# V projection of the first head group moved behind q and k, and one softmax exp per head instead of one for two heads

## The chip, the cores and the metric

The kernel runs on 8 cores of one Trainium2 chip, the same program on each; core b works on batch element b and the cores exchange nothing. The metric is the device time of the slowest core in microseconds (us), lower is better. Engines: PE is TensorE, ACT is ScalarE, DVE is VectorE, POOL is GpSimd, SP is SyncE. Each runs its own instruction stream in order, and streams meet through semaphores.

## What is computed

One transformer-like layer on x of shape (8, 4096, 1024), with 16 heads of 64:

```python
xn = _layernorm(x, axis=-1)
s = _L0_attn_ref(xn, Wq, bq, Wk, bk, Wv, bv, Wo, bo)   # rope on q, k; causal softmax; output projection
g = _silu(_L0_ffn_ref(xn, w_gate, w_up, w_down))       # silu(gate) * up, then down
x = x + s * g
```

The attention scores are exp'ed without subtracting a maximum, and divided by their sum afterwards. The change touches only the v projection and the exp.

## The kernel before

Every instruction is recorded by `E(engine, function, after=tokens)` or `DMA(engine, ...)` into one list per engine and replayed in that order, so the order of the Python code is the order on each engine. `after` holds tokens of a semaphore per engine. A `Buf` remembers the tokens of its writers (`w`) and readers (`r`); `rd()` gives the writers, `wr()` both, `setw` replaces them, `addw` adds one. A wait for a token that is known to the engine is left out. PE never waits for itself; ACT and DVE can, and then wait for the completion of their own earlier instruction.

*Layernorm loop* (lines 340 to 394, 32 row tiles of 128 rows). SP loads a tile of x into one of three slots. DVE takes statistics (lines 352, 354, 356), ACT the square root (359), DVE the reciprocal and the bias (364, 367), ACT scales to bf16 (373), PE transposes the eight blocks into PSUM (381), and DVE copies them to `xnT` (389), the transposed input that stays on chip. Then `qkv_v_tile(0, rt)` computes V for this row tile and the four heads of groups 0 and 1: eight matmuls of 256 columns and one for the bias (307, 313) into C0 or C1 in turn, and two copies on ACT (324, 329) into `Vt2[0]` and `Vt2[1]`.

*Head groups* (g = 0 to 7, two heads each). `qkv_qk` computes q, then k: for each 1024 of the 4096 columns sixteen matmuls into two banks (426), bias on DVE (434), a swap of rotary halves by four DMAs on SP within on-chip memory, and three DVE operations (454, 458, 463). For g = 2, 4, 6 a block `qkv_v(g)` of 32 V tiles follows. Then POOL issues the weight loads of the next group and nine DMAs that convert ffn weights, and `attention(g)` runs.

*Attention.* For each `it` (eight blocks of 512 queries) the keys are cut into groups of up to three blocks of 128, the last group being the diagonal one. `step(k)` emits, on PE, the scores of head 0 for group k and of head 1 for group k-1, interleaved h0, h1, h0, h1, ..., each 64 rows deep on its own half of the array (569). Head 0 uses PSUM banks 0 to 2 of S6, head 1 banks 3 to 5. The exp follows on ACT: where both heads have a full group of 1536 columns, one exp of 3072 (589, "merged"); elsewhere one per head (603). The context matmuls (644) of head 0 for group k-1 and of head 1 for group k-2 come next on PE, before the scores of step k+1. At step 1 the normalisation of the block before is flushed (501, 507). Merged steps in it = 2 to 7: 1, 3, 4, 5, 7 and 8, that is 28 a group and 224 in all.

*Second part.* Output projection and ffn over eight blocks of 512 columns, from about 2610 us on. The change does not touch it.

Of the kernel before, what the change touches and what calls it, by code (L numbers as in the profile page):

```python
# [10 lines left out]
AF = mybir.ActivationFunctionType  # L11
# [8 lines left out]
NDC = D // 128  # L20
# [99 lines left out]
def build_program(S):  # L120
# [27 lines left out]
    with stack:  # L148
# [3 lines left out]
        xnT = sb("xnT", [128, max(NDC * S, 32256)], BF16)  # L152
# [9 lines left out]
        onesr = sb("onesr", [1, 128], BF16)  # L162
# [10 lines left out]
        bvs = rct.ap()[0:1, 1024:2048]  # L173
# [6 lines left out]
        Vt2 = [SCR.ap()[:, 2 * S + h * VT_HALF: 2 * S + (h + 1) * VT_HALF]  # L180
               for h in range(2)]
# [7 lines left out]
        wv_sl = SCR.ap()[:, base + 10240:base + 12288]  # L189
# [23 lines left out]
        C0 = pst("C0", [128, 512], F32)  # L213
        C1 = pst("C1", [128, 512], F32)
# [23 lines left out]
        b_xnT, b_ctxT = B(), B()  # L238
        b_Qg, b_Kg = B(), B()
        b_Vt2 = [B(), B()]  # L240
# [59 lines left out]
        t = DMA("pool", wvs_s, wv4[:, :, 1, :], rr(wv_l[1]))  # L300
        b_wv.addw(t)

        def qkv_v_tile(g, jt):
            reg = (C0 if jt % 2 == 0 else C1).ap()[:, 0:256]
            bank = b_C[jt % 2]
            for dc in range(NDC):
                E("pe", lambda te, j=jt, d=dc, r=reg: te.matmul(  # L307
                    r[:, :], xnT.ap()[:, d * S + j * 128: d * S + j * 128 + 128],
                    wv_sl[:, d * 256:(d + 1) * 256],
                    start=(d == 0), stop=False, skip_group_check=True),  # L310
                    after=b_xnT.rd() + b_wv.rd() + (bank.wr() if dc == 0 else ()),
                    signal=False)
            mmt = E("pe", lambda te, r=reg, g_=g: te.matmul(  # L313
                r[:, :], onesr.ap()[:, :], bvs[:, g_ * 128:(g_ + 2) * 128],
                start=False, stop=True, skip_group_check=True),
                after=(mem_tok, cs_tok), signal=True)
            bank.setw(mmt)
            b_wv.addr(mmt)
            dst0 = Vt2[0][:, jt * 130: jt * 130 + 130].rearrange(
                "p (b c) -> p b c", b=2, c=65)  # L320
            dst1 = Vt2[1][:, jt * 130: jt * 130 + 130].rearrange(
                "p (b c) -> p b c", b=2, c=65)
            srcv = reg.rearrange("p (h b c) -> p h b c", h=2, b=2, c=64)
            et = E("act", lambda sc, d_=dst0, s_=srcv: sc.activation(  # L324
                d_[:, :, 0:64], s_[:, 0, :, :], AF.Copy),
                after=(mmt,) + b_Vt2[0].wr(), signal=True)
            bank.addr(et)
            b_Vt2[0].addw(et)
            et = E("act", lambda sc, d_=dst1, s_=srcv: sc.activation(
                d_[:, :, 0:64], s_[:, 1, :, :], AF.Copy),  # L330
                after=(mmt,) + b_Vt2[1].wr(), signal=True)
            bank.addr(et)
            b_Vt2[1].addw(et)


        p0ps = [S6_bf[:, 0:1024], S6_bf[:, 1024:2048]]
        b_p0ps = [b_SAb[0], b_SAb[1]]
        xnT4 = xnT.ap()[:, 0:NDC * S].rearrange("p (a r c) -> p a r c", a=NDC, r=nRT, c=128)
# [1 line left out]
        for rt in range(nRT):  # L340
            sl = rt % 3
            sl2 = rt % 2
            q0 = rt % 2
            lnst_s = lnst.ap()[:, q0 * 12:(q0 + 1) * 12]
            lnag_s = lnag.ap()[:, q0 * 2:(q0 + 1) * 2]
            lnsq_s = lnsq.ap()[:, q0:q0 + 1]
            b_lnag_s = b_lnag[q0]
            b_lnsq_s = b_lnsq[q0]
            xt = DMA("sp", xq_sl[sl], xsl[sl][:, :], xin[rt * 128:(rt + 1) * 128, :],
                     after=b_xsl[sl].wr())  # L350
            b_xsl[sl].setw(xt)
            ts1 = E("dve", lambda v, s=sl, L=lnst_s: v.bn_stats(L[:, 0:6], xsl[s][:, 0:512]),
                    after=b_xsl[sl].rd(), signal=True)
            ts2 = E("dve", lambda v, s=sl, L=lnst_s: v.bn_stats(L[:, 6:12], xsl[s][:, 512:1024]),
                    after=b_xsl[sl].rd(), signal=True)
            agt = E("dve", lambda v, L=lnst_s, A=lnag_s: v.bn_aggr(A[:, :], L[:, :]),
                    after=(ts1, ts2) + b_lnag_s.wr(), signal=True)
            b_lnag_s.setw(agt)
            sqt = E("act", lambda sc, A=lnag_s, Q=lnsq_s: sc.activation(
                Q[:, :], A[:, 1:2], AF.Sqrt, bias=epsv.ap()[:, :]),  # L360
                    after=(agt, cs_tok, eps_tok) + b_lnsq_s.wr(), signal=True)
            b_lnag_s.addr(sqt)
            b_lnsq_s.setw(sqt)
            rct2 = E("dve", lambda v, r=rt, Q=lnsq_s: v.reciprocal(lnsc.ap()[:, r:r + 1], Q[:, :]),
                     after=(sqt,), signal=True)
            b_lnsq_s.addr(rct2)
            stt = E("dve", lambda v, r=rt, A=lnag_s: v.scalar_tensor_tensor(
                lnbi.ap()[:, r:r + 1], A[:, 0:1], -1.0,
                lnsc.ap()[:, r:r + 1], ALU.mult, ALU.mult),
                    after=(rct2,), signal=True)  # L370
            b_lnag_s.addr(stt)
            b_ln.addw(stt)
            xnbt = E("act", lambda sc, s=sl, s2=sl2, r=rt: sc.activation(
                xnb0[s2][:, :], xsl[s][:, :], AF.Identity,
                bias=lnbi.ap()[:, r:r + 1], scale=lnsc.ap()[:, r:r + 1]),
                after=(stt,) + b_xsl[sl].rd() + b_xnb0[sl2].wr(), signal=True)
            b_xsl[sl].addr(xnbt)
            b_xnb0[sl2].setw(xnbt)
            ptok = None
            for dc in range(NDC):  # L380
                ptok = E("pe", lambda te, s2=sl2, d=dc: te.transpose(
                    p0ps[s2][:, d * 128:(d + 1) * 128],
                    xnb0[s2][:, d * 128:(d + 1) * 128], idn.ap()[:, :]),
                    after=(cs_tok, xnbt) + (b_p0ps[sl2].wr() if dc == 0 else ()),
                    signal=True)
            b_xnb0[sl2].addr(ptok)
            b_p0ps[sl2].setw(ptok)
            psv = p0ps[sl2].rearrange("p (a c) -> p a c", a=NDC, c=128)
            ctok = E("dve", lambda v, r=rt, pv=psv: v.tensor_copy(  # L389
                xnT4[:, :, r, :], pv[:, :, :]),  # L390
                after=(ptok,), signal=True)
            b_p0ps[sl2].addr(ctok)
            b_xnT.addw(ctok)
            qkv_v_tile(0, rt)

        ndbg_e = [0]
        dbg_extra = []
# [70 lines left out]

        def qkv_v(g):
            for jt in range(nJT):  # L470
                qkv_v_tile(g, jt)

        sgrp = [0]
        cpar = [0]
# [43 lines left out]
        def attention(g):  # L518
# [6 lines left out]
            for it in range(nIT):  # L525
# [17 lines left out]
                def step(k):  # L543
# [35 lines left out]
                    for sp_ in specs:  # L579
                        h2, gk, grp, Sreg, b_Sb, klo, dep0, wtot, is_diag, stok = sp_  # L580
                        for bb in b_Sb:
                            bb.setw(stok)
                        b_Qg.addr(stok)
                        b_Kg.addr(stok)
                    merged = (len(specs) == 2 and specs[0][7] == 1536
                              and specs[1][7] == 1536 and not specs[0][8]
                              and not specs[1][8])
                    if merged:
                        etok = E("act", lambda sc, P_=Pb: sc.activation(  # L589
                            P_[:, 0:3072], S6.ap()[:, 0:3072], AF.Exp, scale=0.125),  # L590
# [90 lines left out]
        for g in range(NG):  # L681
            qkv_qk(g, "q")
            qkv_qk(g, "k")
            if g % 2 == 0 and g > 0:
                qkv_v(g)
            if g == 0:
                tq0 = early_dump("Qg0", Qg, [128, S], BF16)
                if tq0 is not None:
                    b_Qg.addr(tq0)
                tk0 = early_dump("Kg0", Kg, [128, S], BF16)  # L690
                if tk0 is not None:
                    b_Kg.addr(tk0)
                tv0 = early_dump("Vt0", Vt2[0][:, 0:VT_COLS], [128, VT_COLS], BF16)
                if tv0 is not None:
                    b_Vt2[0].addr(tv0)
            ptoks = None
            if g + 1 < NG:
                tq = DMA("pool", wqs_s, wq_sl.rearrange("p (a c) -> p a c", a=NDC, c=128),
                         rr(wq_l[g + 1]), after=b_wq.wr())
                tk = DMA("pool", wks_s, wk_sl.rearrange("p (a c) -> p a c", a=NDC, c=128),  # L700
                         rr(wk_l[g + 1]), after=b_wk.wr())
                ptoks = [tq, tk]
                if g % 2 == 1:
                    tv = DMA("pool", wvs_s, wv4[:, :, 0, :], rr(wv_l[g + 1]),
                             after=b_wv.wr())
                    tv2 = DMA("pool", wvs_s, wv4[:, :, 1, :], rr(wv_l[g + 2]),
                              after=b_wv.wr())
                    ptoks += [tv, tv2]
            emit_conversions(9 if g < NG - 1 else 100)
            attention(g)  # L710
            if ptoks:
                b_wq.setw(ptoks[0])
                b_wk.setw(ptoks[1])
                if len(ptoks) > 2:
                    b_wv.setw(ptoks[2])
                    b_wv.addw(ptoks[3])
# [363 lines left out]
```

How the kernel before makes its waits and increments, by code:

```python
            def body(engine, ops=ops):  # L109
                for fn, waits, incs in ops:
                    for sem, val in waits:
                        engine.wait_ge(sem, val)
                    ins = fn(engine)
                    for sem, n in incs:
                        ins.then_inc(sem, n)
```

## Time and profile before

| | us |
|---|---|
| median of 2 runs | 4220.99 (4216.7 to 4225.29) |
| the profiled execution | 4214.27 |
| its span, slowest core (5) | 4212.7 |
| the other cores' spans | 4187.9 to 4212.3 |
| layernorm loop with V of group 0 | to about 245 |
| q and k of group 0, until its first scores | about 245 to 320 |
| attention of group 0 | about 320 to 538 |
| eight groups | until about 2605 |

All numbers of the profile are of one execution. An engine's busy time is the sum of its instructions; PEld is the loading of weights into the array. Square brackets at the end of a timeline row give the engine's idle time ahead and what ended it. The shape of an operation is out<-in, partitions x elements.

### The profile page before, as it was taken

The page shows a single profiled execution, that of the slowest core. Times are in us where ns is not written, and L with a number is a line of the kernel's source. Part 1 is how long each engine was busy: PE and PEld are TensorE (multiplying, and loading weights), DVE is VectorE, ACT ScalarE, POOL GpSimd, SP SyncE. Part 2 cuts the span into 40 slices and gives each one's busy share as a digit, 9 for nine tenths or more (in the row PEclk, how much of TensorE's full clock was granted, in tenths as well). Part 3 has the DMA queues.
Part 4 walks back from the last instruction along what each step waited for, and adds up shares of the span by engine and source line. Part 5 has one row for each costly group of instructions (what it writes and reads, how often), then busy time and mean ns, then how long its engine had stood idle before and what let it go on. Part 6 is the DMA issues. An engine that isn't in the chain of part 4 may idle for free.

```text
span 4212.7 us, 38156 instructions; the slowest of 8 cores (4187.9 to 4212.7 us)
## 1 busy us (share of the span) xinstructions
PE 2871.5 (68%) x12800; PEld 1136.1 (27%) x12800; DVE 769.8 (18%) x1600; ACT 1492.9 (35%) x1475; POOL 82.3 (2%) x117
## 2 busy tenths in 40 slices
PE   3446656676656676656766664778786969787887
PEld 2221121231211231211321211333242423333332
DVE  2331031121131221221210310111111111111111
ACT  2206616526526446356266265211111111111111
POOL 0000010000010000000000000000000000000000
PEclk9987878888868888968978777899899989999999
DMA  4231040030040020020300002334342434333333
GB/s 106 75 48 10 1 53 0 5 44 1 6 47 0 17 32 0 20 33 0 70 1 1 20 0 54 91 100 139 94 145 93 146 104 129 113 121 116 114 120 105
DMA packets 221228, 250.06 MB, mean 59 GB/s; under 512 B 101584, under 2 KB 150736, under 8 KB 220400
## 3 DMA queue, kind: packets, MB, share of 16 engines
q10 hardware_dynamic: 110592, 151.04, 11.8%
q0 software_dynamic: 84336, 29.45, 6.4%
q1 hardware_dynamic: 26112, 67.13, 5.2%
q8 instruction: 109, 1.79, 0.2%
q14 instruction: 79, 0.65, 0.1%
HBM read 241.25 MB, written 35.65 MB: 66 GB/s over the span
## 4 chain that ended last, share of the span: by engine, by line
PE 44%; ACT 24%; DMA 12%; DVE 8%; issue 7%; SPq 3%; ACTq 1%; DVEq 0%; POOL 0%; POOLq 0%
ACT SCR L589 11%; PE S L569 9%; ACT SCR L603 8%; PE S L848 8%; PE S L860 7%; DMA SCR<-wsc 6%; PE C L307 4%; PE C L644 4%; DMA SCR<-SCR 4%; PE S L829 3%; SPq L99 3%; PE S L801 2%; PE S L918 2%; ACT rct L491 1%; DVE SCR L434 1%
## 5 line engine op out<-in xcount | busy, mean ns | idle before, releaser
L569 PE MATMUL S<-SCR 64*128 64x512 bf16 (+3 forms) x2304 | 449.3, 438 | 610.9 <-ACT SCR L589 265.4
L589 ACT ACTIVATE SCR<-S 128x3072 bf16<-128x3072 f32 x224 | 611.8, 2731 | 307.3 <-PE S L569 307.3
L644 PE MATMUL C<-SCR 128*128 128x512 bf16 (+3 forms) x2304 | 637.2, 417 | 107.7 <-DVE SCR L618 57.4
L603 ACT ACTIVATE SCR<-S 128x1536 bf16<-128x1536 f32 (+3 forms) x320 | 381.5, 1195 | 437.4 <-PE S L569 427.3
L848 PE MATMUL S<-xnT,SCR 128*128 128x512 bf16 x1536 | 382.4, 394 | 9.7 <-DMA SCR<-wsc 8.1
L569 PEld LDWEIGHTS S<-SCR 64*128 64x128 bf16 x2304 | 130.6, 102 | 927.0 <-issue 891.0
L870 ACT ACTIVATE xnT<-S 128x512 bf16<-128x512 f32 x192 | 114.7, 597 | 741.9 <-DMA SCR<-wsc 565.5
L426 PE MATMUL S<-xnT,SCR 128*128 128x512 bf16 x1024 | 280.0, 437 | 130.8 <-DVE SCR L434 130.8
L860 PE MATMUL S<-xnT,SCR 128*128 128x512 bf16 x1536 | 365.4, 381 | 0.8 <-DMA SCR<-wsc 0.7
L644 PEld LDWEIGHTS C<-SCR 128*128 128x128 bf16 x2304 | 206.7, 106 | 514.3 <-issue 396.8
L618 DVE TENSOR_TENSOR SCR<-SCR,tri_s 128x128 bf16<-128x128 bf16 x512 | 80.9, 219 | 1215.8 <-ACT SCR L603 1215.6
L918 PE MATMUL S<-xnT,SCR 128*128 128x512 bf16 x576 | 181.0, 423 | 138.7 <-DMA SCR<-wsc 116.7
L875 DVE TENSOR_TENSOR xnT<-xnT,S 128x512 bf16<-128x512 bf16 x192 | 132.0, 688 | 708.2 <-PE S L860 700.5
L848 PEld LDWEIGHTS S<-xnT,SCR 128*128 128x128 bf16 x1536 | 152.4, 101 | 206.4 <-issue 46.2
L860 PEld LDWEIGHTS S<-xnT,SCR 128*128 128x128 bf16 x1536 | 151.2, 99 | 187.2 <-issue 10.6
L426 PEld LDWEIGHTS S<-xnT,SCR 128*128 128x128 bf16 x1024 | 108.8, 109 | 299.3 <-issue 220.4
L307 PE MATMUL C<-SCR,xnT 128*128 128x256 bf16 x1024 | 160.2, 309 | 32.4 <-DVE xnT L389 29.2
L324 ACT ACTIVATE SCR<-C 128x128 bf16<-128x128 f32 x128 | 36.0, 281 | 365.3 <-PE C L313 365.3
L801 PE MATMUL S<-ctxT,SCR 128*128 128x512 bf16 x512 | 121.5, 399 | 54.4 <-DMA SCR<-wo_l 32.1
L829 PE MATMUL S<-xnT,SCR 128*128 128x512 bf16 x576 | 155.6, 379 | 2.0 <-DVE xnT L875 2.0
L507 DVE TENSOR_TENSOR ctxT<-ceb,C 64x512 bf16<-64x512 bf16 x128 | 87.0, 680 | 310.2 <-PE C L501 299.5
L945 ACT ACTIVATE xnT<-S 128x512 bf16<-128x512 f32 x24 | 14.3, 597 | 353.1 <-PE C L918 212.5
(77 smaller groups left out, 1655.3 us busy)
## 6 DMA issues: line engine op xcount, KB each, us to landing
SCR<-wsc ACTq DMA_DIRECT2D x384, 256.0 KB, 3.0
SCR<-wsc ACTq DMA_DIRECT2D x384, 128.0 KB, 2.1
ctxT<-x SPq DMA_DIRECT2D x32, 512.0 KB, 4.3
SCR<-SCR SPq DMA_DIRECT2D x256, 64.0 KB, 2.0
SCR<-x SPq DMA_DIRECT2D x32, 512.0 KB, 5.5
out<-SCR SPq DMA_DIRECT2D x32, 512.0 KB, 3.0
wsc<-wg_l POOLq DMA_DIRECT2D x24, 256.0 KB, 15.1
wsc<-wu_l POOLq DMA_DIRECT2D x24, 256.0 KB, 12.8
```

What stands on the lines that cost most here:

```text
L307: E("pe", lambda te, j=jt, d=dc, r=reg: te.matmul(r[:, :], xnT.ap()[:, d * S + j * 128: d * S + j * 128 + 128], wv_sl[:, d * 256:(d + 1) * ...
L426: mmt = E("pe", lambda te, i=it, d=dc, r=reg, w=w_ap: te.matmul(r[:, :], w[:, d * 128:(d + 1) * 128], xnT.ap()[:, d * S + i * 512: d * S + ...
L569: S_=Sreg, i_=it, kl=klo: te.matmul(S_[0:128, o:o + w_], Kg[kl:kl + 64, j * 128:(j + 1) * 128], Qg[kl:kl + 64, i_ * 512 + r_: i_ * 512 + r ...
L589: etok = E("act", lambda sc, P_=Pb: sc.activation(P_[:, 0:3072], S6.ap()[:, 0:3072], AF.Exp, scale=0.125), after=(specs[0][9], specs[1][9] ...
L603: etok = E("act", lambda sc, w_=wexp, h_=h2, P_=Pb: sc.activation(P_[:, h_ * 1536: h_ * 1536 + w_], S6.ap()[:, h_ * 1536: h_ * 1536 + w_], ...
L644: sp=(is_diag and kk == len(grp) - 1): te.matmul(C_.ap()[0:128, r_:r_ + w_], Vt[:, j * 130 + v_: j * 130 + v_ + 128], P_[:, h_ * 1536 + o: ...
L801: mt = E("pe", lambda te, o=oc, d=dc, r=reg, i=it: te.matmul(r[:, :], wo_bf[:, o * 1024 + d * 128: o * 1024 + (d + 1) * 128], ctxT.ap()[:, ...
L829: dt = E("pe", lambda te, h=hcj, o=oc, s=slj: te.matmul(dn_ap[o][:, :], wdA_sl[s][:, o * 128:(o + 1) * 128], hpr[:, h * 512:(h + 1) * 512] ...
L848: gt = E("pe", lambda te, d=dc, s=sl, x_=xnt_c: te.matmul(gateb[:, :], wg_sl[s][:, d * 128:(d + 1) * 128], x_[:, d * 512:(d + 1) * 512], s ...
L860: ut = E("pe", lambda te, d=dc, s=sl, x_=xnt_c: te.matmul(upb[:, :], wu_sl[s][:, d * 128:(d + 1) * 128], x_[:, d * 512:(d + 1) * 512], sta ...
L875: hp = E("dve", lambda v, h=hc: v.tensor_mul(hpr[:, h * 512:(h + 1) * 512], sgb[:, :], upb[:, :]), after=(sg, ut) + b_hpr.wr(), signal=True)
L918: dt = E("pe", lambda te, h=hc, o=oc, s=sl: te.matmul(dn_ap[o][:, :], wdB_sl[s][:, o * 128:(o + 1) * 128], hpr[:, h * 512:(h + 1) * 512], ...
```

## The change

Two edits, independent of each other.

1. `qkv_v_tile(0, rt)` is no longer called in the layernorm loop; the tile's code moves into `qkv_v(g)`, and `qkv_v` is called for g = 0 too, behind its q and k. The instructions of a V tile and their number stay the same.
2. `merged` is always False: a step whose two heads have full groups issues two exps of 1536 columns, each waiting for its own head's scores, into the same halves of the same `Pslot` as before.

```diff
-        def qkv_v_tile(g, jt):
-            reg = (C0 if jt % 2 == 0 else C1).ap()[:, 0:256]
...
             b_p0ps[sl2].addr(ctok)
             b_xnT.addw(ctok)
-            qkv_v_tile(0, rt)
...
         def qkv_v(g):
             for jt in range(nJT):
-                qkv_v_tile(g, jt)
+                reg = (C0 if jt % 2 == 0 else C1).ap()[:, 0:256]
+                bank = b_C[jt % 2]
...
-                    merged = (len(specs) == 2 and specs[0][7] == 1536
-                              and specs[1][7] == 1536 and not specs[0][8]
-                              and not specs[1][8])
+                    merged = False
                     if merged:
...
             qkv_qk(g, "q")
             qkv_qk(g, "k")
-            if g % 2 == 0 and g > 0:
+            if g % 2 == 0:
                 qkv_v(g)
```

The branch that now always runs:

```python
                            etok = E("act", lambda sc, w_=wexp, h_=h2, P_=Pb: sc.activation(
                                P_[:, h_ * 1536: h_ * 1536 + w_],
                                S6.ap()[:, h_ * 1536: h_ * 1536 + w_],
                                AF.Exp, scale=0.125),
                                after=(stok,) + b_Pb.wr(), signal=True)
                            for bb in b_Sb:
                                bb.addr(etok)
                            b_Pb.addw(etok)
```

## Rows read from the trace of the kernel before

**Rows 1.** The page: span, chain by engine, and the issue of the x loads.
```profile
span 4212.7 us, 38156 instructions; the slowest of 8 cores (4187.9 to 4212.7 us)
...
PE 44%; ACT 24%; DMA 12%; DVE 8%; issue 7%; SPq 3%; ACTq 1%; DVEq 0%; POOL 0%; POOLq 0%
...
ctxT<-x SPq DMA_DIRECT2D x32, 512.0 KB, 4.3
```
**Rows 2.** Chain in order of time, 0 to 330 us: start, us, what.
```profile
242.02 0.70 DVE xnT L389
242.86 1.87 PE C L307 x8
245.04 5.44 PE S L426 x16
```
**Rows 3.** Timeline, 0 to 60 us: start, us, engine, line, operation.
```profile
22.29 0.69 DVE L389 COPY xnT<-S 128x1024 bf16<-128x1024 bf16 x1 [2.65 <-PE S L381]
...
38.46 0.69 DVE L389 COPY xnT<-S 128x1024 bf16<-128x1024 bf16 x1 [2.65 <-PE S L381]
...
40.44 0.21 DVE L356 BATCH_NORM_AGGREGATE lnag<-lnst 128x2 f32<-128x12 f32 x1
...
41.80 0.28 ACT L329 ACTIVATE SCR<-C 128x128 bf16<-128x128 f32 x1
41.96 0.30 ACT L359 ACTIVATE lnsq<-lnag,epsv 128x1 f32<-128x1 f32 x1
...
45.44 0.69 DVE L389 COPY xnT<-S 128x1024 bf16<-128x1024 bf16 x1 [2.65 <-PE S L381]
```
**Rows 4.** Timeline, last k matmuls and first scores of group 0.
```profile
292.91 3.61 PE L426 MATMUL S<-xnT,SCR 128*128 128x512 bf16 x16 [1.71 <-DVE SCR L434]
...
320.11 1.26 PE L569 MATMUL S<-SCR 64*128 64x512 bf16 x8 [23.58 <-DVE SCR L463]
```
**Rows 5.** Chain in order of time around the V block of group 2.
```profile
874.29 6.55 PE S L426 x16
...
881.92 0.98 PE C L307 x8
...
918.82 0.72 PE S L569 x8
```
**Rows 6.** Groups of instructions by shape: busy us, mean ns, idle before.
```profile
L589 ACT ACTIVATE SCR<-S 128x3072 bf16<-128x3072 f32 x224 | 611.8, 2731 | 307.3 <-PE S L569 307.3
...
L603 ACT ACTIVATE SCR<-S 128x1536 bf16<-128x1536 f32 x112 | 162.6, 1451 | 8.9 <-PE S L569 2.8 <-ACT SCR L603 0.4
...
L603 ACT ACTIVATE SCR<-S 128x512 bf16<-128x512 f32 x48 | 28.7, 597 | 19.3 <-PE S L569 17.1
```
**Rows 7.** Chain in order of time, 495 to 532 us, in attention of group 0.
```profile
500.01 1.48 PE S L569 x6
...
501.63 2.74 ACT SCR L589
...
504.51 0.85 PE S L569 x6
...
505.50 2.74 ACT SCR L589
```
**Rows 8.** Stretches in attention: busy us and count by engine, granted clock, DMA.
```profile
498.00:501.00 3.00, 2.44 (x10) 0.63 (x9) 1.06 (x2) 1.87 (x1) 0.00 (x0) 0.50 0.00 0
504.00:527.00 23.00, 13.35 (x72) 4.56 (x72) 0.00 (x0) 16.20 (x7) 0.00 (x0) 1.00 0.00 1
```
**Rows 9.** Timeline in attention of group 0: single rows of exps and scores.
```profile
322.71 2.37 ACT L603 ACTIVATE SCR<-S 128x1280 bf16<-128x1280 f32 x2
...
497.14 2.73 ACT L589 ACTIVATE SCR<-S 128x3072 bf16<-128x3072 f32 x1 [1.71 <-PE S L569]
...
527.70 0.82 PE L569 MATMUL S<-SCR 64*128 64x512 bf16 x4 [1.64 <-ACT SCR L589]
528.23 2.14 ACT L603 ACTIVATE SCR<-S 128x512 bf16<-128x512 f32 x2 [0.67 <-PE S L569]
```

More of the change, by code:

```diff
@@ L301, in build_program @@
         b_wv.addw(t)
-        def qkv_v_tile(g, jt):
-            reg = (C0 if jt % 2 == 0 else C1).ap()[:, 0:256]
[L305 to L333, printed above, removed]
         p0ps = [S6_bf[:, 0:1024], S6_bf[:, 1024:2048]]
@@ L470, in qkv_v @@
             for jt in range(nJT):
-                qkv_v_tile(g, jt)
+                reg = (C0 if jt % 2 == 0 else C1).ap()[:, 0:256]
+                bank = b_C[jt % 2]
+                for dc in range(NDC):
+                    E("pe", lambda te, j=jt, d=dc, r=reg: te.matmul(
+                        r[:, :], xnT.ap()[:, d * S + j * 128: d * S + j * 128 + 128],
+                        wv_sl[:, d * 256:(d + 1) * 256],
+                        start=(d == 0), stop=False, skip_group_check=True),
+                        after=b_xnT.rd() + b_wv.rd() + (bank.wr() if dc == 0 else ()),
+                        signal=False)
+                mmt = E("pe", lambda te, r=reg, g_=g: te.matmul(
+                    r[:, :], onesr.ap()[:, :], bvs[:, g_ * 128:(g_ + 2) * 128],
+                    start=False, stop=True, skip_group_check=True),
+                    after=(mem_tok, cs_tok), signal=True)
+                bank.setw(mmt)
+                b_wv.addr(mmt)
+                dst0 = Vt2[0][:, jt * 130: jt * 130 + 130].rearrange(
+                    "p (b c) -> p b c", b=2, c=65)
+                dst1 = Vt2[1][:, jt * 130: jt * 130 + 130].rearrange(
+                    "p (b c) -> p b c", b=2, c=65)
+                srcv = reg.rearrange("p (h b c) -> p h b c", h=2, b=2, c=64)
+                et = E("act", lambda sc, d_=dst0, s_=srcv: sc.activation(
+                    d_[:, :, 0:64], s_[:, 0, :, :], AF.Copy),
+                    after=(mmt,) + b_Vt2[0].wr(), signal=True)
+                bank.addr(et)
+                b_Vt2[0].addw(et)
+                et = E("act", lambda sc, d_=dst1, s_=srcv: sc.activation(
+                    d_[:, :, 0:64], s_[:, 1, :, :], AF.Copy),
+                    after=(mmt,) + b_Vt2[1].wr(), signal=True)
+                bank.addr(et)
+                b_Vt2[1].addw(et)
         sgrp = [0]
```

## The prediction, made before the changed kernel ran

> **What bounds the kernel now.** I read the spans of the cores first (4187.9 to 4212.7 us, so near to each other that the slowest core speaks for all), then the chain that ended last. PE holds 44% of it and ACT 24%, no engine all of it [rows 1]: the stages have different limits, and each edit has to be priced in its own stage.
>
> The chain in order of time shows two stretches that matter here. From 22 to 245 us a pattern of about 7 us repeats 31 times: copy on DVE, V matmuls on PE, the scale of the next row tile on ACT, transposes, copy. The timeline tells why the V matmuls are in it. ACT runs in program order. The square root of tile 8 starts at 41.96, 0.16 us after the second V eviction of the tile before started (41.80), although its own input, the bn_aggr on DVE, was ready at 40.44 + 0.21 = 40.65 [rows 3]. So the loop runs through the V tile, at 45.44 - 38.46 = 6.98 us a tile.
>
> In attention the chain is a ping-pong without overlap: the merged exp of 3072 columns (2.74 us), then PE's six score matmuls, then the next exp [rows 7]. From 501.63 to 505.50 that is 3.87 us. ACT sits idle for 1.13 us of it, because it waits for scores that could not start before the exp had freed all six banks.
>
> **Edit A: the V tiles of group 0 leave the layernorm loop.** Removed from the loop: the stretch from aggr to square root. The square root now follows the aggr by one hand-over, about 0.15 us, so it starts at 40.80. From there to the next copy nothing changes: 45.44 - 41.96 = 3.48 us [rows 3]. Copy to copy becomes (40.80 - 38.46) + 3.48 = 5.82 us instead of 6.98. The first copy stays at 22.29, since it waits for the constants and not for V. Thirty-one periods of 5.82 are 180.4; some hand-overs run late in the old loop, about 1.1 us in sum ((242.02 - 22.29) - 9.19 for the first - 30 x 6.98), and I keep that. Last copy: 22.3 + 180.4 + 1.1 = 203.8. A matmul that waits for a copy starts 0.84 us after the copy's start (242.02 to 242.86), so the first q matmul runs at 204.6 instead of 245.04 [rows 2]: **40.5 us saved**.
> Is a load late next? Three x slots are in use, and a slot is free once its tile is scaled. From there to the bn_stats three tiles on are at least two periods, 11.6 us, and a load lands in 4.3 [rows 1]. No.
>
> Added: a block of 32 V tiles behind q and k. Groups 2, 4 and 6 have that block already. In group 2 the last k matmuls end at 874.29 + 6.55 = 880.84 and the scores start at 918.82 [rows 5]: 38.0 us, 1.19 us a tile, bound by PE. In group 0 the last k matmuls end at 292.91 + 3.61 = 296.52 and the scores start at 320.11, after PE idled for 23.6 us until the last rotary step on DVE [rows 4]. Since V doesn't need that step, the block covers this idle time. Its cost is 38.0 - 23.6 = **14.4 us**. The cheap copies on ACT (two a tile) lie under PE. Moved past: nothing on SP; on POOL the weight loads of the next group and the conversions follow the last q and k matmuls as before, and what they delay (the last swap of halves) is what the block hides. The bound from above is a block at the pace of the loop, 1.87 us for eight V matmuls where group 2 takes 0.98 [rows 2, 5]: 32 x 0.89 = 28 us more, about 33 with its bias row. I take the fast pace: the same work stands ahead of the block in all groups.
> Edit A in sum: -40.5 + 14.4 = **-26 us**.
>
> **Edit B: the 224 merged exps become 448 of 1536 columns.** Count: it = 2 to 7 have 1, 3, 4, 5, 7 and 8 merged steps, 28 a group. What a pair costs on ACT: two of 1451 ns, and since both heads of a step note their exp in the same buffer record, the second one waits for the first one's completion. The mixed pair at 528.23 shows that price: 2.14 - 0.597 - 1.451 = 0.09 us [rows 6, 9]. A pair takes 1.45 + 0.09 + 1.45 = 2.99 us against 2.73: +0.26.
> The Trainium skill (ScalarE: Activation LUTs, "What ACT_TABLE_LOAD costs") puts an ACTIVATE with immediates at 186 ns plus 0.833 ns a column, which speaks against the split; by it alone 224 x 0.186 = 42 us would be lost. The rows agree on the fixed part (2 x 1451 - 2731 = 171 ns).
>
> What it gives back: the exp of head 0 no longer waits for head 1's last scores, and the scores of head 0 no longer wait for the exp of head 1. PE takes the matmuls in order h0, h1, h0, h1, h0, h1; a pair of them on the two halves of the rows runs side by side, and the three pairs take 0.85 us, of which one record is 0.38-0.39 and each further pair about 0.215. New order of events: h0's first matmul runs early, then h1's first waits for the end of exp 1 (0.14 us of hand-over: 505.50 is preceded by scores that began 0.15 after the exp's end, 501.63 + 2.73 = 504.36 to 504.51 [rows 7]). With it runs h0's second, and 0.215 later h0's third. From the start of the last h0 matmul to the start of its exp I take 0.53 (527.70 to 528.23, where h0 has just one matmul [rows 9]), less 0.05 for one wait instruction that the first exp of a split pair does not need: 0.215 + 0.01 + 0.48 = 0.70. Period: 1.45 + 0.09 + 1.45 + 0.14 + 0.70 = **3.83 us** against 3.87. So the longer ACT time is just bought back: -0.03 us.
> There are 22 transitions from merged to merged in a group, 176 in all. Of them 17 x 8 = 136 run as above: 136 x -0.03 = -4. The other 5 x 8 = 40 are the first of each it. There the exps are 501.63 - 497.14 = 4.49 apart [rows 7, 9] because PE runs at the lower of its two levels, 1.2 GHz (granted 0.50 from 498 to 501, 1.00, that is 2.4 GHz, from 504 to 527 [rows 8]). They come right after the diagonal blocks and the first, single exp of the it, for which PE had to wait. At that level the scores take 1.62 to their exp (500.01 to 501.63), a pair takes 0.43, and skipping one is worth more: 1.45 + 0.09 + 1.45 + 0.14 + (1.62 - 0.43 - 0.05) = 4.27, 40 x -0.22 = -9. The 48 steps that leave the merged stretch lose 0.26 on ACT and win it back when the narrower h0 exp follows at once; I take 0, with bounds of -0.4 and +0.26 each (-19 and +12).
> Edit B: -4 - 9 + 0 = **-13 us**. Bounds of one transition: from -0.2 (no wait between the exps: the pair at 322.71, 2.37 us for 1280 twice, overlaps by 0.1 [rows 9]) to +0.26 (all of ACT's extra time counts), 176 times: -35 and +46.
>
> **Sum.** -26 - 13 = -39. The profiled execution took 4214.3 (span 4212.7), so it would take 4175. The median of the runs shown is 4221.0, 6.7 above it; on that level the forecast is **4182 us**.
>
> **Rivals.**
> *1. The split costs what ACT pays (other side).* If h1's first matmul, held back by its wait, cannot pair with h0's second, or the head start is lost in another way, the period grows by up to the whole 0.26. On all 224 steps: +59, with A +33, so 4254. For it: PE keeps program order, so h0 can't run ahead of the held matmul by more than one. Against it: the 64-row matmuls do pair in rows 7. It decides from 26/224 = 0.12 us a step on. The Trainium skill (TensorE: Matmul & The Clock Gate, "The mechanism") says that matmuls start and end strictly in order; no row here contradicts it. Chance 15%, and 13% for something between it and the forecast (4196 to 4245).
> *2. The exps follow each other without the wait's gap.* -34 for 176 transitions, so 4148. Against it: the 0.09 of rows 9 for just such a pair. 9%.
> *3. PE falls to its lower level in the steady steps.* Then 136 periods are 4.27 against 3.87: +54 - 9 - 26, so 4240. For it: 40 steps run like that now. Against: PE's work a step is the same and its longest pause gets shorter (1.6 to about 1.3 us). 5%.
> *4. The V block runs at the pace of the loop*: +33, so 4215. 5%.
> *5. The layernorm loop doesn't get shorter,* because x loads or DVE then set it: at half the gain 4202. DVE idles 2.65 us ahead of each copy [rows 3], so it has room. 3%.
> The forecast itself, 4168 to 4196: 50%.
>
> **Numbers.** From 4158 to 4250 lie the forecast, 3, 4, 5, the cases between, half of 1 and part of 2: about 8 in 10. A change over 2% (about what a measurement of this kernel can tell from none) would be below 4137 or above 4305. Only several prices missed together reach either, 2% each; within 2%: 96%.
>
> **What would show it.** Layernorm loop: square root right behind bn_aggr, copies 5.8 us apart, first q matmul near 205. Group 0: V matmuls in one block of 38 us, scores at 205 + 51.5 + 38 = 294 instead of 320. Attention: two exps of 1451 ns per step with 0.09 between, steps 3.83 apart, the first one 4.27. I am wrong if head 0's exp does not start earlier than head 1's scores allow (then rival 1), or if the granted clock in steady steps is 0.5.

## The result, and the profile after

| | before | after |
|---|---|---|
| profiled execution, us | 4214.3 | 4194.7 |
| its span, slowest core | 4212.7 | 4193.1 |
| ratio of after to before, timed side by side | | 0.9954, 95% interval 0.9939 to 0.9968 |

The ratio, applied to the 4221 us on which the forecast stands, is a gain of 19 us (14 to 26) and a time of 4202. The forecast was 39 us and 4182. So the sign is right and the size half of it. A kernel on 8 cores has executions in which one die (four of the cores) runs slower: ratios here leave them out, one run below has too few others for a ratio, and a number in brackets is of an execution that was disturbed in this way.

I cut the eight cores' traces into four stretches and take the means over the cores. The columns: start of the first exp; the eight attention stretches, each from its first to its last exp, summed; the seven stretches between them (q, k, V of the next groups); from the last exp to the end.

| mean over 8 cores, us | first exp | attention | between | rest | span |
|---|---|---|---|---|---|
| before | 319.4 | 1713.2 | 561.1 | 1608.2 | 4201.9 |
| after | 304.4 | 1705.7 | 562.3 | 1611.9 | 4184.3 |
| difference | -15.0 | -7.5 | +1.2 | +3.7 | -17.6 |

Edit A is in the first column (forecast -26), edit B in the second (forecast -13). The last two hold no edit. In the runs below they still move by about 10 us: the sum between groups is 549 to 578 us over the cores of the two kernels. The cause of this stays open.

The page after: span, chain by engine, and the group that now holds all exps of 1536 columns (from the groups by shape).
```profile
span 4193.1 us, 38947 instructions; the slowest of 8 cores (4173.5 to 4193.1 us)
...
PE 44%; ACT 24%; DMA 12%; DVE 8%; issue 8%; SPq 3%; ACTq 1%; DVEq 0%; POOL 0%; POOLq 0%
...
L596 ACT ACTIVATE SCR<-S 128x1536 bf16<-128x1536 f32 x560 | 812.6, 1451 | 290.5 <-PE S L564 264.9 <-ACT SCR L596 1.1
```
The 224 exps of 2731 ns are gone; 448 joined the 112 of [rows 6], at the same 1451 ns. There are 791 instructions more, though only 224 exps came in: the others are waits.

The chain after, in order of time around the end of the layernorm loop and the V block (against [rows 2, 4]).
```profile
210.98 0.70 DVE xnT L356
211.92 5.29 PE S L392 x16
...
259.97 3.61 PE S L392 x16
...
301.55 0.72 PE S L564 x8
```
The first q matmul runs at 211.9: 33 us earlier than in [rows 2], where 40.5 were forecast. The V block takes 301.55 - 263.58 = 38.0, as forecast.

One tile of the loop in the timeline after (against [rows 3]).
```profile
34.39 0.69 DVE L356 COPY xnT<-S 128x1024 bf16<-128x1024 bf16 x1 [2.87 <-PE S L348]
...
36.38 0.21 DVE L323 BATCH_NORM_AGGREGATE lnag<-lnst 128x2 f32<-128x12 f32 x1
36.74 0.29 ACT L326 ACTIVATE lnsq<-lnag,epsv 128x1 f32<-128x1 f32 x1 [3.72 <-DVE lnag L323]
...
37.40 0.16 DVE L334 SCALAR_TENSOR_TENSOR lnbi<-lnag,lnsc 128x1 f32<-128x1 f32 x1
37.82 1.24 ACT L340 ACTIVATE ctxT<-ctxT,lnbi,lnsc 128x1024 bf16<-128x1024 f32 x1 [0.79 <-DVE lnbi L334]
...
39.31 1.01 PE L348 MATMUL S<-id_s,ctxT 128*128 128x128 bf16 x8 [5.03 <-ACT ctxT L340]
40.43 0.69 DVE L356 COPY xnT<-S 128x1024 bf16<-128x1024 bf16 x1 [2.87 <-PE S L348]
```
The square root does stand right behind the bn_aggr now. But from square root to copy it is 40.43 - 36.74 = 3.69 us, where [rows 3] have 3.48. DVE's idle time ahead of the copy, which held neither V nor anything of the edit, grew from 2.65 to 2.87. The period is 6.04.

The first transition of an it in attention after, then two steady ones (against [rows 7]). In a row of two exps the time is that of the pair.
```profile
479.13 2.99 ACT L596 ACTIVATE SCR<-S 128x1536 bf16<-128x1536 f32 x2 [1.67 <-PE S L564]
...
481.93 1.78 PE L564 MATMUL S<-SCR 64*128 64x512 bf16 x6
...
483.49 2.99 ACT L596 ACTIVATE SCR<-S 128x1536 bf16<-128x1536 f32 x2 [1.36 <-PE S L564]
...
487.33 2.99 ACT L596 ACTIVATE SCR<-S 128x1536 bf16<-128x1536 f32 x2 [0.85 <-PE S L564]
...
488.92 0.37 PE L564 MATMUL S<-SCR 64*128 64x512 bf16 x1
...
490.46 0.80 PE L564 MATMUL S<-SCR 64*128 64x512 bf16 x5 [1.17 <-ACT SCR L596]
...
491.17 2.99 ACT L596 ACTIVATE SCR<-S 128x1536 bf16<-128x1536 f32 x2 [0.85 <-PE S L564]
```
A pair takes 2.99, the steady period is 491.17 - 487.33 = 3.84 (forecast 2.99 and 3.83), the first transition 483.49 - 479.13 = 4.36 (forecast 4.27), and PE shows the order of events that was forecast: one score matmul of head 0 runs ahead at 488.92, the other five wait for the second exp. They stand behind head 1's first matmul in PE's order, and here PE keeps that order; the Trainium skill says the same of matmuls (TensorE: Matmul & The Clock Gate, "The mechanism"). The granted clock is 0.50 from 479 to 483 us and 1.00 from 487 to 506, so the steady steps run at 2.4 GHz.

### The profile page after: what moved, and what is told of

It reads as the page before. It is cut to its first block, busy times and chain, and to the rows that moved or that the text cites. A ratio compares the mean times of both kernels' runs of the same rounds, so it can differ in the third digit from the quotient of the medians.

```text
span 4193.1 us, 38947 instructions; the slowest of 8 cores (4173.5 to 4193.1 us)
## 1 busy us (share of the span) xinstructions
PE 2908.7 (69%) x12800; PEld 1144.1 (27%) x12800; DVE 769.9 (18%) x1600; ACT 1532.3 (37%) x1699; POOL 82.3 (2%) x117
## 4 chain that ended last, share of the span: by engine, by line
PE 44%; ACT 24%; DMA 12%; DVE 8%; issue 8%; SPq 3%; ACTq 1%; DVEq 0%; POOL 0%; POOLq 0%
ACT SCR L596 19%; PE S L564 9%; PE S L841 8%; PE S L853 7%; DMA SCR<-wsc 6%; PE C L637 5%; DMA SCR<-SCR 3%; PE C L440 3%; PE S L822 3%; SPq L99 3%; PE S L794 2%; PE S L911 2%; ACT rct L486 1%; DVE SCR L400 1%; PE S L392 1%
## 5 line engine op out<-in xcount | busy, mean ns | idle before, releaser
L596 ACT ACTIVATE SCR<-S 128x1536 bf16<-128x1536 f32 (+3 forms) x768 | 1029.8, 1344 | 711.6 <-PE S L564 681.9
L564 PE MATMUL S<-SCR 64*128 64x512 bf16 (+3 forms) x2304 | 526.4, 438 | 515.6 <-ACT SCR L596 429.0
L564 PEld LDWEIGHTS S<-SCR 64*128 64x128 bf16 x2304 | 149.2, 102 | 881.8 <-issue 846.9
L348 PE MATMUL S<-id_s,ctxT 128*128 128x128 bf16 x256 | 32.3, 306 | 178.5 <-ACT ctxT L340 178.5
L440 PE MATMUL C<-SCR,xnT 128*128 128x256 bf16 x1024 | 134.0, 274 | 0.0
```

Source lines behind the costliest of these rows:

```text
L440: E("pe", lambda te, j=jt, d=dc, r=reg: te.matmul(r[:, :], xnT.ap()[:, d * S + j * 128: d * S + j * 128 + 128], wv_sl[:, d * 256:(d + 1) * ...
L564: S_=Sreg, i_=it, kl=klo: te.matmul(S_[0:128, o:o + w_], Kg[kl:kl + 64, j * 128:(j + 1) * 128], Qg[kl:kl + 64, i_ * 512 + r_: i_ * 512 + r ...
L596: etok = E("act", lambda sc, w_=wexp, h_=h2, P_=Pb: sc.activation(P_[:, h_ * 1536: h_ * 1536 + w_], S6.ap()[:, h_ * 1536: h_ * 1536 + w_], ...
```

## The experiments

The runs in the order in which they were made. Unless it is said otherwise an edit is made to the changed kernel, and ratios are against the kernel before.

| | ratio (95%) | first exp | attention | between | rest |
|---|---|---|---|---|---|
| A alone | 0.9986 (0.9967 to 1.0006) | 304.2 | 1714.9 | 565.5 | 1613.1 |
| B alone | 0.9998 (0.9973 to 1.0024) | 321.7 | 1706.9 | 567.7 | (1620.8) |
| fewer waits in the loop | 0.9937 (0.9913 to 0.9961) | 296.6 | 1705.2 | 570.3 | 1612.6 |
| exps don't wait for exps | 0.9873 (0.9817 to 0.9928) | 304.8 | 1652.5 | 564.7 | 1616.2 |
| V in the gap of the loop | 0.9879 (0.9843 to 0.9915) | 282.7 | 1710.3 | 570.7 | (1647.1) |
| PE by head throughout | 1.0201 (1.0134 to 1.0268) | 304.6 | 1784.7 | 571.9 | 1609.5 |
| all of these | no ratio | 282.0 | 1786.1 | 566.8 | 1610.2 |
| PE by head in steady steps | 0.9697 (0.9683 to 0.9712) | 304.7 | 1598.0 | 566.4 | 1608.3 |
| best | 0.9555 (0.9541 to 0.9570) | 281.9 | 1566.7 | 557.9 | 1611.2 |
| best without the order | 0.9819 (0.9785 to 0.9854) | 281.7 | 1653.0 | 571.4 | 1606.9 |

The last four columns are means over the cores, as above, of the one profiled execution.

**The two edits one by one.** First A with the merged exp restored, then B with V left where it was.
```diff
-                    merged = False
+                    merged = (len(specs) == 2 and specs[0][7] == 1536 ...
```


> Edit A alone: V of group 0 in its block, the merged exp kept. My reading of the two traces, as means over the eight cores: the first scores come 14.6 us earlier (316.8 to 302.3), so this kernel should gain about 15 us on the kernel before (ratio 0.9965), with the layernorm loop at 6.03 us a tile. The forecast's own working said 26 (0.994). If the two edits help each other (the rival), A alone gains clearly less than 15 or B alone less than 7.

> Edit B alone: two exps a step, V left in the layernorm loop. My reading: the eight attention stretches shrink by 7.5 us in sum (1713 to 1706), nothing else moves: ratio 0.998. The forecast's working said 13 (0.997). Rival 1 of the forecast (ACT's extra 0.26 us a step counts in full) says +59 us, ratio 1.014.


The stretches fall out as expected: A alone moves the first exp to 304.2 and leaves attention (1714.9), B alone shortens attention to 1706.9 and leaves the first exp (321.7). So in the stretches that hold the edits they don't help each other. The times are less sharp and don't exclude it: A alone gains 0.14% (at most 0.33%, where 0.35% were expected), B alone 0.02% with an interval of 0.25% to either side. They can't tell 15 and 7 us from less. The time of A alone just misses what was expected; the last two columns of its profile, which hold no edit, are 9 us longer than in the kernel before. Rival 1 (1.014) is out.

**The waits of the loop.** The recorder emits a wait unless the engine has seen that token or a later one. In the kernel before, the V tile's instructions waited for tokens of PE, ACT and DVE, and the instructions behind them could do without these waits. The waits in front of each ACT instruction of one tile, before and after, from the recorded program:
```
before  L359 ACTIVATE lnsq    [waits sem_dve]
        L373 ACTIVATE ctxT    [waits sem_dve,xq0]
        L324 ACTIVATE SCR<-C  [waits sem_pe,sem_act]
        L329 ACTIVATE SCR<-C  [waits sem_act]
after   L326 ACTIVATE lnsq    [waits sem_dve,sem_act]
        L340 ACTIVATE ctxT    [waits sem_dve,xq0,sem_act,sem_pe]
```
The experiment leaves out what the DVE token implies anyway:
```diff
-                after=(agt, cs_tok, eps_tok) + b_lnsq_s.wr(), signal=True)
+                after=(agt, cs_tok, eps_tok), signal=True)
...
-                after=(stt,) + b_xsl[sl].rd() + b_xnb0[sl2].wr(), signal=True)
+                after=(stt,) + b_xsl[sl].rd(), signal=True)
...
-                    after=(cs_tok, xnbt) + (b_p0ps[sl2].wr() if dc == 0 else ()),
+                    after=(cs_tok, xnbt),
```


> The changed kernel, and in the layernorm loop four wait instructions a tile are left out that say nothing new (each is implied by the DVE token that is waited for anyway): ACT's waits for itself (square root and scale), ACT's wait for PE ahead of the scale, PE's wait for DVE ahead of the transposes. My theory: these waits are what made the period 6.03 instead of 5.82, 0.055 us each on ACT and 0.106 on PE; the period falls to about 5.77 (four waits: 3 x 0.055 + 0.106 = 0.27), the first q matmul comes at about 204 instead of 212, 8 us are gained on the changed kernel. Rival: waits already satisfied cost nothing, and the loop is slower because PE or DVE wakes up later after a longer pause: period stays at 6.03.


One tile of its timeline:
```profile
37.00 0.21 DVE L323 BATCH_NORM_AGGREGATE lnag<-lnst 128x2 f32<-128x12 f32 x1
37.30 0.29 ACT L326 ACTIVATE lnsq<-lnag,epsv 128x1 f32<-128x1 f32 x1 [3.55 <-DVE lnag L323]
...
37.97 0.16 DVE L334 SCALAR_TENSOR_TENSOR lnbi<-lnag,lnsc 128x1 f32<-128x1 f32 x1
38.28 1.24 ACT L340 ACTIVATE ctxT<-ctxT,lnbi,lnsc 128x1024 bf16<-128x1024 f32 x1 [0.68 <-DVE lnbi L334]
...
39.66 1.01 PE L348 MATMUL S<-id_s,ctxT 128*128 128x128 bf16 x8 [4.75 <-ACT ctxT L340]
40.78 0.69 DVE L356 COPY xnT<-S 128x1024 bf16<-128x1024 bf16 x1 [2.65 <-PE S L348]
```
From the aggr to the copy it is 40.78 - 37.00 = 3.78 us instead of 40.43 - 36.38 = 4.05: 0.27, the sum of the four waits. Square root to copy is back at 3.48. The first exp comes 7.8 us earlier (296.6). The trace of the changed kernel also has the wait instructions themselves: the four ahead of ACT's scale stand at 37.595, 37.650, 37.705 and 37.760, 0.055 us apart, and the first of them is the one for DVE's result of 37.56. The satisfied ones come behind it, so each delays the scale. So a wait that is already satisfied costs its time when it stands on the critical path, and the rival, a slow wake-up, falls. The ratios (0.9937 against 0.9954) agree with 7 us, but their intervals overlap and don't show it alone.

**No exp waits for an exp.**
```diff
+                        pbw = tuple(t for t in b_Pb.wr() if t[0] is not sch.esem["act"])
...
-                                after=(stok,) + b_Pb.wr(), signal=True)
+                                after=(stok,) + pbw, signal=True)
```


> The changed kernel, but the exps wait for no exp: the second exp of a step no longer waits for the completion of the first (they write disjoint halves). My theory: the gap of 0.09 us between them becomes an overlap of about 0.10, the steady period falls from 3.84 to about 3.65, the 176 transitions and the mixed steps give 35 to 45 us: about 0.991 of the changed kernel, 0.986 of the kernel before. Rival: the end of the second exp is set by PE's scores of head 1 and not by the first exp; then the period stays at 3.84.


Two steady steps of its timeline:
```profile
490.83 2.79 ACT L597 ACTIVATE SCR<-S 128x1536 bf16<-128x1536 f32 x2 [0.85 <-PE S L564]
...
494.47 2.79 ACT L597 ACTIVATE SCR<-S 128x1536 bf16<-128x1536 f32 x2 [0.85 <-PE S L564]
```
A pair takes 2.79 instead of 2.99, the period is 3.64. The Trainium skill (ScalarE: Activation LUTs, "What ACT_TABLE_LOAD costs") lets back-to-back ACTIVATEs overlap by about 93 ns; here it is 2 x 1.451 - 2.79 = 0.11. Attention gets 53 us shorter, more than the 35 to 45 expected. By the starts of the exps 29 us of it are in the 136 steady transitions (0.2 each), nothing is in the 40 first ones of an it (4.36 both times), and 24 are in the other steps. The wait was recorded because both heads share one buffer record. What the changed kernel has won in attention (7.5 us) is an eighth of what splitting the exp gives without it (1713.2 to 1652.5).

**V in the gap.** The matmuls of tile rt-1 stand on PE ahead of the transposes of tile rt, their copies behind the scale on ACT.
```diff
             b_ln.addw(stt)
+            vmt = v_mm(0, rt - 1) if rt > 0 else None
             xnbt = E("act", ...)
...
+            if rt > 0:
+                v_evict(0, rt - 1, vmt)
             ptok = None
```


> The changed kernel, but the V tiles of group 0 go back into the layernorm loop in a place where they hold up nothing: the matmuls of row tile rt-1 stand on PE ahead of the transposes of tile rt, their two copies on ACT behind the scale of tile rt. My theory: what cost 1.2 us a tile in the kernel before was ACT's order (square root behind the V copies), not the work itself, so this loop takes about 5.9 us a tile (it gets a wait or two back), ends near 210 plus 2.3 for the last tile, and the block of 38 us goes away while the wait for the last rotary step (20.9 us) is open again: first scores near 284 instead of 302, 17 us faster than the changed kernel. Rival: PE's or ACT's share of the V tile lengthens the loop wherever it stands; then the loop is back at about 7 us and this kernel is slower than the changed one.


One tile, of core 0:
```profile
35.93 0.69 DVE L390 COPY xnT<-S 128x1024 bf16<-128x1024 bf16 x1 [2.71 <-PE S L382]
...
36.77 1.86 PE L307 MATMUL C<-SCR,xnT 128*128 128x256 bf16 x8 [0.94 <-DVE xnT L390]
...
39.20 1.24 ACT L372 ACTIVATE ctxT<-ctxT,lnbi,lnsc 128x1024 bf16<-128x1024 f32 x1 [0.68 <-DVE lnbi L365]
40.34 0.42 ACT L328 ACTIVATE SCR<-C 128x128 bf16<-128x128 f32 x2
...
40.58 1.01 PE L382 MATMUL S<-id_s,ctxT 128*128 128x128 bf16 x8 [1.63 <-ACT ctxT L372]
41.70 0.69 DVE L390 COPY xnT<-S 128x1024 bf16<-128x1024 bf16 x1 [2.65 <-PE S L382]
```
The loop takes 5.77 us a tile with all of V in it, and the first exp comes at 282.7, 21.7 us earlier than in the changed kernel (17 to 18 were expected; the tile's own waits also spare others again, as in the kernel before). So V was not too much for the loop. It stood in the wrong place in ACT's order.

**PE by head.** In each step: scores of head 0, context of head 0, scores of head 1, context of head 1.
```diff
-                    for i in range(maxlen):
-                        for sp_ in specs:
...
+                    scores(by[0]); exps(by[0])
+                    ctx(0, k - 1)
+                    scores(by[1]); exps(by[1])
+                    ctx(1, k - 2)
```


> The changed kernel, but PE's order within a step is by head: scores of head 0 (three matmuls), context of head 0, scores of head 1, context of head 1. The pairing of the two heads' 64-row matmuls is given up. My theory: the split exps could not overlap with scores because in the interleaved order head 1's first matmul, waiting for the end of the second exp, stands ahead of head 0's second; without that, the next scores of a head run under the other head's exp and ACT sets the pace: 1.35 + 1.54 = 2.89 us a step, PE 12 x 0.215 = 2.6 us of it. Steady transitions 136 x -0.9 = -120 us, about -150 in all, ratio 0.96. Rival: losing the pairing (0.64 us a step) and weight loads that cannot hide within one half of the rows make PE the bound at 3.3 us or more; then the gain is under 80 us.


The steady step falls to 3.01 us, near the 2.89 expected, but PE is the engine that is never idle, where ACT was expected to be. And the kernel is 2% slower, where 4% less was expected. Rows of its timeline, the first two at the start of an it, the others steady; then stretches (length, busy time and count of PE, PEld, DVE, ACT, POOL, granted clock, DMA) and one diagonal block:
```profile
353.20 1.23 PE L612 MATMUL C<-SCR 128*128 128x512 bf16 x4 [2.68 <-DVE SCR L588]
...
358.30 1.44 PE L560 MATMUL S<-SCR 64*128 64x512 bf16 x3 [2.48 <-ACT SCR L577]
...
506.93 0.82 PE L560 MATMUL S<-SCR 64*128 64x512 bf16 x3
...
507.68 0.82 PE L612 MATMUL C<-SCR 128*128 128x512 bf16 x3
...
509.94 0.82 PE L560 MATMUL S<-SCR 64*128 64x512 bf16 x3
```
```profile
353.00:363.00 10.00, 6.81 (x17) 1.59 (x19) 2.10 (x4) 4.12 (x4) 0.00 (x0) 0.50 0.00 0
363.00:370.00 7.00, 6.66 (x19) 1.33 (x16) 0.00 (x0) 4.24 (x3) 0.00 (x0) 0.50 0.00 0
370.00:380.00 10.00, 10.00 (x25) 2.53 (x25) 0.63 (x4) 5.59 (x4) 0.00 (x0) 0.50 0.01 2
...
500.00:510.00 10.00, 10.00 (x42) 2.78 (x41) 0.00 (x0) 9.59 (x8) 0.00 (x0) 1.00 0.01 2
```
```profile
524.47 0.70 PE L612 MATMUL C<-SCR 128*128 128x512 bf16 x4 [0.74 <-DVE SCR L588]
...
525.16 0.70 PE L560 MATMUL S<-SCR 64*128 64x512 bf16 x4
```
Around the start of an it PE waits 2.68 us for the mask and 2.48 for an exp, and runs at 1.2 GHz (granted 0.50). It still runs at that level from 370 to 380, where it is never idle and gets 25 matmuls done in 10 us instead of 42; without pairs a step has twelve of them in sequence, 5.1 us at 0.43 each, where the interleaved order needs nine slots, 3.9 us. In the diagonal block the context, waiting for the mask on DVE, now stands ahead of the next scores. All of this is in attention: 1784.7 against 1705.7.

**All together, with this order.** The edits above combined.


> All that the other runs point to in one kernel: V tiles in the gap of the layernorm loop, the empty waits of that loop left out, heads in order on PE, no exp waiting for an exp. If the parts add: -150 (heads) -17 (V) -6 (waits) and up to -0.19 us a step more (-30) where ACT is the bound, on top of the changed kernel: about 0.95 of the kernel before. If PE is the bound in attention already in the run before this one, the missing wait gives nothing.


About 0.95 was expected; the profiled execution took 4278 us, longer than the kernel before. Attention takes 1786.1, no less than in the run before, with the exps' wait gone: in this order ACT's saving is worth nothing, as the expectation had it for the case that PE is the bound. The -150 us for the order had failed already.

**PE by head in the steady steps only.**
```diff
+                    steady = (k >= 3 and len(specs) == 2 and specs[0][7] == 1536
+                              and specs[1][7] == 1536 and not specs[0][8]
+                              and not specs[1][8])
...
+                    if steady:
+                        scores(specs[0])
+                        ctx(0, k - 1)
+                        scores(specs[1])
+                        ctx(1, k - 2)
+                    maxlen = (0 if steady else
+                              max((len(s[2]) for s in specs), default=0))
```


> The changed kernel, with PE's order by head only in the steady steps (k of 3 and more, both heads with a full group; 17 a group of heads, 136 in all); everywhere else the interleaved order stays. My theory of the slower run with the order by head throughout: the steady step did fall to 3.01 us, but at the starts of each it and around the diagonal blocks, where PE runs at its lower level (1.2 GHz), the unpaired scores cost twice, and the context of the diagonal block stood ahead of scores that were ready. So only the gain should be left here: 136 x (3.84 - 3.01) = 113 us on the changed kernel, ratio about 0.969 of the kernel before. Rival: PE falls to its lower level in the steady steps too, since half of the array stands empty while one head's scores run; then the gain is under half of that.


The start of its steady stretch, and one stretch of 220 us as sum:
```profile
475.92 1.78 PE L618 MATMUL S<-SCR 64*128 64x512 bf16 x6
...
477.48 19.11 ACT L650 ACTIVATE SCR<-S 128x1536 bf16<-128x1536 f32 x13 [1.35 <-PE S L618]
...
479.17 0.82 PE L564 MATMUL S<-SCR 64*128 64x512 bf16 x3
...
482.18 0.82 PE L564 MATMUL S<-SCR 64*128 64x512 bf16 x3
```
```profile
340.00:560.00 220.00, 163.63 (x634) 51.35 (x632) 46.96 (x106) 126.31 (x107) 3.57 (x5) 0.85 0.05 10
```
ACT runs 13 exps on end in 19.11 us, and a step takes 482.18 - 479.17 = 3.01. The granted clock over these 220 us is 0.85, near the 0.88 of the changed kernel, where the order by head throughout had 0.78. Attention is 108 us shorter than in the changed kernel (113 expected), the ratio 0.9697 (0.969 expected). The losses of the run with the order throughout were thus in the steps outside the steady ones. By the starts of its exps, against the changed kernel, its steady transitions save 104 us, the first transition of each it takes 5.73 us instead of 4.36 (+55), and all other steps together lose 128. How that divides between unpaired matmuls and the context in front was not tried apart.

**The best kernel, and the same without the order.**


> All gains in one kernel: order by head in the steady steps, no exp waiting for an exp, V tiles in the gap of the layernorm loop, the loop's empty waits left out. On top of the run with the order alone: -22 us (first scores at 280 instead of 302), and the missing wait gives its 0.2 us only where ACT is the bound, that is outside the steady steps: 53 - 136 x 0.2 = 26 us. About -160 us on the changed kernel, 0.957 of the kernel before.

> As the run before, with PE's interleaved order kept: no exp waiting for an exp (-53 us in attention), V tiles in the gap and the loop's empty waits left out (first scores at 280 instead of 302, -22 us). If these add, -75 us on the changed kernel, 0.977 of the kernel before.


The first comes out as expected: 0.9555 (0.957). The second does not: 0.9819, with 0.977 outside its interval. Its stretches are as expected (281.7 and 1653.0, that is -75 us in sum), but by its ratio some 20 us of that are missing. Of these 9 are in the stretch between groups (571.4 against 562.3), which holds no edit; the rest stays open. The best kernel takes 4.5% less time than the kernel before.

## Why the prediction was half right

- **The order of the loop, and what held the square root: right.** It follows the bn_aggr by 0.15 us.
- **"From there to the next copy nothing changes: 3.48 us": wrong, and this is the largest error.** It was 3.69, 0.21 more on each of 31 periods, 6.5 us of the 7.3 that are missing at the first q matmul (211.9 instead of 204.6). The V tile was not only work in the loop; its waits also carried what ACT and PE then knew, and with it gone two more waits of 0.055 us stand ahead of ACT's scale and one of 0.106 ahead of PE's transposes: 0.22. (A third new one on ACT, ahead of the square root, is within the 0.15 us of hand-over that I had allowed.) The run with fewer waits gave them back.
- **The V block: 38.0 us, right; its cover, 23.6 us, mis-sized.** That was the wait of the slowest core. The other cores' timelines of the kernel before had it as low as 14.7:
```profile
310.31 1.26 PE L569 MATMUL S<-SCR 64*128 64x512 bf16 x8 [14.66 <-DVE SCR L463]
...
316.57 1.26 PE L569 MATMUL S<-SCR 64*128 64x512 bf16 x8 [20.42 <-DVE SCR L463]
...
321.85 1.26 PE L569 MATMUL S<-SCR 64*128 64x512 bf16 x8 [22.87 <-DVE SCR L463]
```
(cores 2, 1 and 3.) The mean from the last k matmul's start to the first scores is 20.9 us, 3 less than on core 5 (24.0), so the block costs 3 us more than the 14.4 forecast. On core 5 alone, the slowest in both profiles, the 14.4 held (from the first q matmul to the first scores 89.6 instead of 75.1). In the mean q and k together also took 0.9 us more (51.9 instead of 51.0). Edit A in sum: -15 instead of -26.
- **A pair at 2.99 and the steady period at 3.83: right for the typical step** (2.99 and 3.84). The price of the own wait and the head start were each read from a row of before and held. The fixed part of an exp, which the split pays once more, is 171 ns by the rows and not the 186 that the prediction set beside it. In sum the 136 transitions gave 1 us and not 4: 3 by the typical step (3.865 to 3.842), less 2 because one in eleven takes longer, up to 4.35. In three quarters of these the granted clock is below 0.7, so PE was still at its lower level for most of the step.
- **The first transition of each it, 4.27: mis-sized.** It is 4.36. At 1.2 GHz the context matmuls hold PE until 481.93, so head 0's early matmul isn't early; the next of head 0 queues behind it. That is 40 x 0.08 = 3 us of the 5.5 that attention misses: -6 instead of -9.
- **The 48 steps that leave the merged stretch, put at 0: mis-sized.** With the steps behind them they cost 2 us, by the starts of the exps. The steps ahead of the merged stretch and the blocks it = 0 and 1, which the forecast left out, gave 3 back. Attention in sum: -1.0 - 5.7 + 2.3 - 3.1 = -7.5.
- **The rivals.** 1 (the split costs what ACT pays) is refuted by the period of 3.84, 3 (lower clock in steady steps) by that and the granted 1.00, but for the few longer transitions, 4 (slow V block) by its 38.0 us, 5 by the loop, which got 0.94 us a tile shorter. Rival 2's mechanism, no gap between exps, was not in this kernel, but the run that made it so gave 53 us. I had priced it at 34 for the 176 transitions, which gave 29, had left out the other steps, and had not seen that the gap was the price of a needless dependency.
- The errors in sum: 7.3 + 3 + 0.9 + 5.5, about 17 of the 20 us between forecast and result. What is left lies within what the stretches without an edit move.

## What to carry to other kernels

Work taken out of a serial loop takes its waits along, and waits for the same tokens appear in front of what stays: list them, since a satisfied one on the critical path costs as well. Give two writers of disjoint halves separate records. Before moving work out of a loop, ask which engine's order makes it late; placed one tile behind, in the gaps, the V tile left the period at 5.77 us, what it is without V and without the four waits (6.04 - 0.27). What splitting an exp in two is worth depends on what then holds the halves: attention got 7.5 us shorter here with a needless wait between them, 61 without it, and 147 with the order by head in the steady steps as well, an order that loses in the other steps.

## What the runs showed of the hardware

- A wait whose condition has long been met took 0.055 us on ACT (three of them) and 0.106 us on PE (one), on the critical path of the layernorm loop. The four of them made 0.27 us of a 6.04 us loop.
- Two exps back to back without a wait overlap by 0.11 us; with a wait for the first one's completion there is a gap of 0.09. The difference of 0.2 us a pair, with what it brings in the mixed steps, was 53 us of this kernel.
- Busy PE did not mean fast PE: with the order by head throughout, PE ran at the granted 0.50 from 363 to 380 us though it was busy for 16.7 of these 17 us; from 353 to 363, already at 0.50, it had been busy for 6.8 of 10, waiting for the mask and an exp, and from 343 to 353, still at 1.00, for 6.1. At 0.50 the order that pairs the 64-row matmuls of two heads was the faster one (first transition of an it 4.36 us against 5.73), at 1.00 the order by head (3.01 against 3.84).
